# Deep rings for gathered and computed expert tiles, and a new order of GpSimd's gathers and scatters

## The chip, the cores and the metric

The kernel runs on one core of a Trainium2 chip. The metric is the device time of one execution in microseconds (us), from the first to the last instruction with what lies around it; lower is better.

## The reference, cut to what matters

```python
x = L0_attn_x                                     # (1, 2048, 128)
x = x + 0.5 * _L0_ffn_ref(_layernorm(x), ...)     # f = 0
x = x + _L0_attn_ref(_layernorm(x), ...)
x = x + 0.5 * _L0_ffn_ref(_layernorm(x), ...)     # f = 1, the same weights

def _L0_ffn_ref(x, Wr, Wg, Wu, Wd):               # 9 experts, top 2, inner width 352
    probs = softmax(x @ Wr)
    topk_w, topk_idx = top_k(probs, 2)            # weights made to sum to 1
    gate = silu(x @ Wg[e]); hidden = gate * (x @ Wu[e])
    out = sum over the two experts of weight * (hidden @ Wd[e])
```

Each of the 2048 tokens goes to 2 of 9 experts, so 4096 rows of 128 numbers pass through an expert. The block does this twice, with attention between.

## The kernel before, in words

A feed-forward pass first normalizes the tokens, writes them to memory (`xn_dram`), and works out which two experts each token takes. The 4096 rows are sorted by expert into slots of 128, so that one tile of 128 slots has one expert. There is room for 40 tiles; 36 of them (`MAIN_TILES`) are always run, and the last 4 (`LATE`) only when the routing needs them, under a branch on `few`.

For each tile j the expert stage does this:

- GpSimd (POOL) **gathers** the 128 token rows by index into a ring `xg` in SBUF: an indirect DMA, L713 (`gather(j)`).
- TensorE (PE) transposes them (L588), ScalarE (ACT) copies the transpose out of PSUM into `xgT` (L644).
- VectorE (DVE) copies the expert's gate and up weights into `wcur` (L691). PE multiplies (L596, 6 products, 12 records), ACT takes the Silu of the gate (L650), DVE multiplies it with the other half (L684), PE multiplies with the down weights (L605).
- ACT copies the result into a ring `yt` (L660), and POOL **scatters** it by index to `y_dram`, one row per token and choice: an indirect DMA, L718 (`scatter(j)`).

Inside PE's body of tile j stand the gate and up products of tile j + 1, the transpose of tile j + 2 and the down product of tile j, so PE runs about two tiles ahead of the scatter.

Both rings have `RING` = 4 places. POOL's order is written out in `experts_gpsimd`: 4 gathers, then for every j a gather of tile j + 4 and the scatter of tile j, in turn. Because the loop runs the gathers up to `j + RING < MAIN_TILES + 1`, tile 36 is gathered as well, and PE transposes it and ACT copies it (`more=2` for tile 34), though it is only used under the branch. A gather into a used place waits until PE has transposed the tile that lay there (`xgT_ps`). A scatter waits for ACT's copy (`y`). ACT's copy into a used place of `yt` waits until its scatter has landed (`y_out`).

When all scatters have landed, POOL writes `marker` (L741), SyncE loads the rows back (`Y`, in the big buffer `shared`), and DVE, ACT and POOL add them to the tokens (L771, L763, L790). After the first pass come a fold of attention weights on PE, 18 idle products that keep PE running, the layer norm and attention; after the second pass the output is written.

Of the kernel before, what the change touches and what calls it, by code (L numbers as in the profile page):

```python
# [27 lines left out]
F32 = mybir.dt.float32  # L28
# [8 lines left out]
P = 128  # L37
T = 2048
D = 128
# [3 lines left out]
K2 = 2  # L43
SLOT_TILES = (K2 * T + E * (P - 1)) // P
# [4 lines left out]
LN_EPS = 1e-5  # L49

SCORE_SAFE = 60.0
RING = 4
NO_ROW = K2 * T
SECOND, FIRST = 0, 1
ROUND = 1.5 * P * 2.0 ** 23
# [117 lines left out]
def macaron_block(nc, ins, const, rope_cos, rope_sin, attn_w, attn_b, attn_rows, out):  # L173
    with ExitStack() as ctx:
        def sb(name, shape, dt):
            return ctx.enter_context(nc.sbuf_tensor(name, shape, dt))

        def sem(name):
            return ctx.enter_context(nc.semaphore(name))
# [50 lines left out]
        idx = sb("idx", [P, 2, SLOT_TILES], I32)  # L230
        few = sb("few", [P, 1], I32)

        xg = sb("xg", [P, RING, D], F32)
        xgT = sb("xgT", [P, 2, P], F32)
        sg = sb("sg", [P, 2, HC * P], F32)
        hidT = sb("hidT", [P, 2, HC, P], F32)
        wcur = sb("wcur", [P, 2, 2, HC * P], F32)
        yt = sb("yt", [P, RING, D], F32)

        shared = sb("shared", [P, RING_TAKES * TAKE * CH], F32)  # L240
        Y = shared[:, 0:K2 * T].rearrange("p (k i d) -> p k i d", k=K2, d=D)
# [1 line left out]
        temp = shared[:, 0:6 * CH].rearrange("p (a b n) -> p a b n", a=3, b=2)  # L243
        parts = shared[:, 6 * CH:10 * CH].rearrange("p (b a n) -> p b a n", b=2, a=PARTS)
        EXP = shared[:, :].rearrange("p (u n) -> p u n", n=CH)

        cosT = sb("cosT", [P, T], F32)
        sinT = sb("sinT", [P, T], F32)
# [17 lines left out]
        largest = sb("largest", [1, 1], F32)  # L266
        safe = sb("safe", [1, 1], I32)

        smax, snext = yt[:, 0:2, :], yt[:, 2:4, :]
        sparts = xg[:, :, :].rearrange("p (a b) n -> p a b n", b=2)  # L270
# [44 lines left out]
        class FfnSems:  # L315
            def __init__(self, n):
                self.ln = LnSems(n)
                self.xn_out = sem(f"{n}_xn_out")
                self.logits = sem(f"{n}_logits")
                self.top2 = sem(f"{n}_top2")  # L320
                self.exp2 = sem(f"{n}_exp2")
                self.both = sem(f"{n}_both")
                self.ranks = sem(f"{n}_ranks")
                self.woff = sem(f"{n}_woff")
                self.onehot = sem(f"{n}_onehot")
                self.slots = sem(f"{n}_slots")
# [3 lines left out]
                self.xg = [sem(f"{n}_xg{s}") for s in range(RING)]  # L330
# [9 lines left out]
                self.y_out = [sem(f"{n}_y_out{s}") for s in range(RING)]  # L340
# [238 lines left out]
        MAIN_TILES = SLOT_TILES - LATE  # L579
# [3 lines left out]
                                  skip_runtime_bounds_check_because="a comparison's result")  # L583

        def tile_transpose_x(pe, s, j, r):
            pe.wait_ge(s.xg[r % RING], (j - r % RING) * (16 // RING) + 16)

            nc.tensor.transpose(PS[:, 0, 0:P], xg[:, r % RING, :], ident).then_inc(s.xgT_ps, 1)  # L588

# [21 lines left out]
        def experts_tensor(pe, s):  # L611
            pe.wait_ge(s.woff, 1)
            tile_transpose_x(pe, s, 0, 0)
            pe.wait_ge(wexp_in, 5 * 16)
            tile_gate_up(pe, s, 0, 0)
            tile_transpose_x(pe, s, 1, 1)

            def tile(j, r, more=2):

                down = load_offset(mybir.EngineType.PE, 1, j)  # L620
                if more >= 1:
                    tile_gate_up(pe, s, j + 1, r + 1)
                if more >= 2:
                    tile_transpose_x(pe, s, j + 2, r + 2)
                tile_down(pe, s, j, r, down)

            STEP = 2 * RING
            with pe.Fori(0, MAIN_TILES // STEP) as n:
                for r in range(STEP):
                    tile(n * STEP + r, r)  # L630
            for j in range(MAIN_TILES // STEP * STEP, MAIN_TILES):
                tile(j, j % STEP, more=2 if j + 1 < MAIN_TILES else 0)
            with pe.If(load_few(mybir.EngineType.PE) == 0):
                tile_gate_up(pe, s, MAIN_TILES, MAIN_TILES)
                tile_transpose_x(pe, s, MAIN_TILES + 1, MAIN_TILES + 1)
                for j in range(MAIN_TILES, SLOT_TILES):
                    tile(j, j % STEP, more=min(2, SLOT_TILES - 1 - j))

        def experts_scalar(act, s):
            def copy_x(j, r):  # L640
                act.wait_ge(s.xgT_ps, j + 1)
                if not (isinstance(j, int) and j < 2):
                    act.wait_ge(s.up, j - 1)
                nc.scalar.copy(xgT[:, r % 2, :], PS[:, 0, 0:P]).then_inc(s.xgT, 1)  # L644

            def silu(j, r):
                act.wait_ge(s.gate, j + 1)
                if not (isinstance(j, int) and j < 2):
                    act.wait_ge(s.hid, j - 1)
                nc.scalar.activation(sg[:, r % 2, :], PS[:, GATE_BANK[r % 2], 0:HC * P], ACT.Silu).then_inc(s.silu, 1)  # L650

            def tile(j, r, more=2):
                if more >= 1:
                    silu(j + 1, r + 1)
                if more >= 2:
                    copy_x(j + 2, r + 2)
# [3 lines left out]
                nc.scalar.copy(yt[:, r % RING, :], PS[:, Y_BANK[r % 2], 0:D]).then_inc(s.y, 1)  # L660

            copy_x(0, 0)
            silu(0, 0)
            copy_x(1, 1)
            for r in range(RING):
                tile(r, r)
            with act.Fori(1, MAIN_TILES // RING - 1) as n:
                for r in range(RING):
                    tile(n * RING + r, r)
            for j in range(MAIN_TILES - RING, MAIN_TILES):  # L670
                tile(j, j % RING, more=2 if j + 1 < MAIN_TILES else 0)
            act.wait_ge(s.woff, 1)
            with act.If(load_few(mybir.EngineType.Activation) == 0):
                silu(MAIN_TILES, MAIN_TILES)
                copy_x(MAIN_TILES + 1, MAIN_TILES + 1)
                for j in range(MAIN_TILES, SLOT_TILES):
                    tile(j, j % RING, more=min(2, SLOT_TILES - 1 - j))

        def experts_vector(dve, s):
            def mult(j, r):  # L680
# [27 lines left out]
        def experts_gpsimd(pool, s, f):  # L708

            def gather(j):  # L710
                if j >= RING:
                    pool.wait_ge(s.xgT_ps, j - RING + 1)
                nc.gpsimd.indirect_dma_start(xg[:, j % RING, :], None, xn_dram[f], bass.IndirectOffsetOnAxis(idx[:, 0, j:j + 1], 0)  # L713
                                             ).then_inc(s.xg[j % RING], 16)

            def scatter(j):
                pool.wait_ge(s.y, j + 1)
                nc.gpsimd.indirect_dma_start(y_dram[f], bass.IndirectOffsetOnAxis(idx[:, 1, j:j + 1], 0), yt[:, j % RING, :], None,  # L718
                                             bounds_check=NO_ROW - 1, oob_is_err=False).then_inc(s.y_out[j % RING], 16)
# [12 lines left out]
            with pool.If(load_few(mybir.EngineType.Pool) == 0):  # L732
                for j in range(MAIN_TILES + 1, SLOT_TILES):
                    gather(j)
                for j in range(MAIN_TILES, SLOT_TILES):
                    scatter(j)
                for r in range(RING):
                    pool.wait_ge(s.y_out[r], 16 * SLOT_TILES // RING)
            for r in range(RING):
                pool.wait_ge(s.y_out[r], 16 * MAIN_TILES // RING)  # L740
            nc.gpsimd.memset(marker[:, :], 0.0).then_inc(s.y_done, 1)  # L741

        def ffn_sync(sp, s, f):
# [731 lines left out]
```

## Time and profile before

| | |
|---|---|
| time, median of 3 runs | 815.71 us (813.68 to 815.88) |
| the profiled execution: its time | 815.14 us |
| the profiled execution: span from first to last instruction | 813.3 us |
| PE busy / DVE / ACT / POOL, share of the span | 87% / 64% / 69% / 25% |
| gathers, scatters in the profile | 74, 72 |

The two expert stages lie at about 43 to 146 us and 692 to 794 us of the span; attention lies between. An engine that is busy for a quarter of the whole span can still be the one that sets the length of a stage, so the views that count here are those of a stage. The profile gives a DMA that POOL issues as a `DMA_INDIRECT` instruction on POOL; the transfer itself goes on after that instruction has ended, and its time from issue to landing stands apart.

### The profile page before, as it was taken

What the parts mean: (1) busy time and instruction counts of PE and PEld (TensorE: products, weight loads), DVE (VectorE), ACT (ScalarE), POOL (GpSimd) and SP (SyncE); (2) the same over time, 40 slices, a digit from 0 to 9 for tenths busy, and PEclk for the clock granted to TensorE, in tenths of its full rate; (3) what the DMA queues carried; (4) which work ended last, traced back from release to release, by engine and by line L of the source; (5) the groups of instructions that cost most, each with busy time, mean ns of one, the idle gap of its engine ahead of it and who ended that gap; (6) DMA issues with size and microseconds to landing.
All of it is one profiled execution on the core that took longest, in us unless ns stands there. A gap on an engine that the chain in (4) does not pass through costs nothing.

```text
span 813.3 us, 14693 instructions
## 1 busy us (share of the span) xinstructions
PE 710.2 (87%) x4890; PEld 340.6 (42%) x4891; DVE 516.5 (64%) x720; ACT 559.2 (69%) x777; POOL 199.7 (25%) x198
## 2 busy tenths in 40 slices
PE   3499999497899999999999999999999994999980
PEld 1378888143222222222222222222222244788870
DVE  7754444678558766966696678668766956544433
ACT  1223333332799999999999999999999942333332
POOL 5057776356000000000000000000000000677772
PEclk9589999598799999999999999999999996999995
DMA  9511111315210110011001001100100001111114
GB/s 290 202 42 48 46 46 47 123 52 180 69 49 16 41 39 20 24 40 33 10 37 39 27 12 39 39 21 19 39 0 0 1 1 53 38 47 43 49 45 158
DMA packets 23444, 43.23 MB, mean 53 GB/s; under 512 B 4226, under 2 KB 15590, under 8 KB 21936
## 3 DMA queue, kind: packets, MB, share of 16 engines
q1 hardware_dynamic: 17872, 30.90, 11.5%
q0 software_dynamic: 4672, 9.06, 3.9%
q10 hardware_dynamic: 864, 2.82, 0.9%
q8 instruction: 20, 0.33, 0.2%
q14 instruction: 16, 0.13, 0.1%
HBM read 30.89 MB, written 12.32 MB: 53 GB/s over the span
## 4 chain that ended last, share of the span: by engine, by line
PE 56%; issue 13%; DVE 8%; ACT 8%; POOL 7%; DMA 6%; SPq 0%; ACTq 0%; DVEq 0%; POOLq 0%
PE PS L1179 25%; PE PS L1152 18%; ACT shared L1220 7%; POOL xg L713 5%; PE PS L596 3%; DMA xg<-xn_dram,idx 3%; POOL y_dram L718 3%; PE PS L840 3%; PE PS L605 2%; DVE XN L426 1%; DMA shared<-y_dram 1%; DVE X L771 1%; PE PS L546 1%; PE PS L459 1%; PE PS L447 1%
## 5 line engine op out<-in xcount | busy, mean ns | idle before, releaser
L1220 ACT ACTIVATE shared<-PS 128x1024 f32<-128x1024 f32 x480 | 443.5, 1110 | 4.7 <-PE PS L1152 3.4
L1179 PE MATMUL PS<-shared,vslot 128*32 128x512 f32 x1920 | 256.9, 608 | 0.1
L1152 PE MATMUL PS<-qslot,kslot 64*128 64x512 f32 x1024 | 204.8, 464 | 8.3 <-ACT shared L1220 7.6
L1152 PEld LDWEIGHTS PS<-qslot,kslot 64*128 64x128 f32 x1024 | 86.6, 185 | 250.7 <-ACT shared L1220 244.3
L433 POOL TENSOR_SCALAR XN<-X,mv,rstd 128x128 f32<-128x128 f32 x9 | 7.5, 842 | 484.5 <-DVE rstd L422 484.5
L596 PE MATMUL PS<-xgT,wcur 128*128 128x128 f32 x864 | 112.8, 280 | 5.7 <-DVE wcur L691 3.3
L1266 DVE SCALAR_TENSOR_TENSOR XNT<-XNT,cosT 128x2048 f32<-128x2048 f32 x48 | 110.0, 2292 | 1.6
L596 PEld LDWEIGHTS PS<-xgT,wcur 128*128 128x128 f32 x864 | 101.8, 191 | 14.4 <-issue 8.5
L684 DVE TENSOR_TENSOR hidT<-PS,sg 128x384 f32<-128x384 f32 x72 | 40.2, 558 | 101.4 <-PE PS L596 101.4
L713 POOL DMA_INDIRECT xg<-xn_dram,idx x74 | 73.6, 995 | 62.6 <-DVE idx L516 40.6
L1275 DVE STREAM_TRANSPOSE sg<-PS 128x512 f32<-128x512 f32 x16 | 11.5, 717 | 118.7 <-PE PS L1179 118.7
L718 POOL DMA_INDIRECT y_dram<-yt,idx x72 | 75.5, 1049 | 31.3 <-issue 18.3
L650 ACT ACTIVATE sg<-PS 128x384 f32<-128x384 f32 x72 | 35.3, 490 | 47.0 <-PE PS L596 47.0
L1179 PEld LDWEIGHTS PS<-shared,vslot 128*32 128x32 f32 x1920 | 37.9, 108 | 70.2 <-issue 68.6
L644 ACT COPY xgT<-PS 128x128 f32<-128x128 f32 x74 | 19.6, 265 | 63.8 <-PE PS L588 63.8
L605 PE MATMUL PS<-Wd,hidT 128*128 (+1 forms) x432 | 61.2, 278 | 0.0
L605 PEld LDWEIGHTS PS<-Wd,hidT 128*128 128x128 f32 (+1 forms) x432 | 53.6, 190 | 0.2
L1250 DVE TENSOR_SCALAR cosT<-PS 128x1024 f32<-128x1024 f32 x32 | 39.1, 1221 | 12.3 <-PE PS L1152 12.1
L691 DVE COPY wcur<-Wgu 128x704 f32 x76 | 45.4, 599 | 2.0 <-issue 0.7
L447 PE MATMUL PS<-zeros_b 128*128 128x512 bf16 x86 | 28.0, 495 | 19.2 <-POOL X L790 11.3
L660 ACT COPY yt<-PS 128x128 f32<-128x128 f32 x72 | 19.1, 265 | 30.8 <-PE PS L605 30.8
L1264 DVE SCALAR_TENSOR_TENSOR XNT<-cosT 128x2048 f32<-128x2048 f32 x16 | 36.7, 2293 | 0.6
(157 smaller groups left out, 507.5 us busy)
## 6 DMA issues: line engine op xcount, KB each, us to landing
kslot<-k_dram SPq DMA_DIRECT2D x30, 256.0 KB
shared<-y_dram SPq DMA_DIRECT2D x16, 256.0 KB, 5.7
qslot<-q_dram SPq DMA_DIRECT2D x31, 128.0 KB
xn_dram<-XN SPq DMA_DIRECT2D x2, 1024.0 KB, 3.9
k_dram<-shared SPq DMA_DIRECT2D x4, 512.0 KB, 3.1
q_dram<-shared SPq DMA_DIRECT2D x8, 256.0 KB, 2.8
Wgu<-in_L_ffn_Wg SPq DMA_DIRECT2D x1, 1584.0 KB, 9.4
Wgu<-in_L_ffn_Wu SPq DMA_DIRECT2D x1, 1584.0 KB, 13.7
```

The costliest lines, as they stand in the source:

```text
L596: last = nc.tensor.matmul(PS[:, bank, n * P:(n + 1) * P], wcur[:, r % 2, half, n * P:(n + 1) * P], xgT[:, r % 2, :], start=True, stop=True)
L605: last = nc.tensor.matmul(PS[:, Y_BANK[r % 2], 0:D], hidT[0:w, r % 2, n, :], wd[0:w, bass.ds(off + n * D, D)], start=(n == 0), stop=(n == ...
L684: nc.vector.tensor_tensor(hidT[:, r % 2, :, :].rearrange("p n t -> p (n t)"), PS[:, UP_BANK[r % 2], 0:HC * P], sg[:, r % 2, :], ALU.mult). ...
L691: nc.vector.tensor_copy(wcur[:, r % 2, :, 0:F], w[:, bass.ds(off, 2 * F)].rearrange("p (g n) -> p g n", g=2)).then_inc(s.wcur, 1)
L713: nc.gpsimd.indirect_dma_start(xg[:, j % RING, :], None, xn_dram[f], bass.IndirectOffsetOnAxis(idx[:, 0, j:j + 1], 0)).then_inc(s.xg[j % R ...
L718: nc.gpsimd.indirect_dma_start(y_dram[f], bass.IndirectOffsetOnAxis(idx[:, 1, j:j + 1], 0), yt[:, j % RING, :], None, bounds_check=NO_ROW ...
L1152: last = nc.tensor.matmul(PS[:, TAKE * (t % BUFS) + j, :], kslot[rows, r, kt * P:(kt + 1) * P].bitcast(F32R), qslot[rows, r, c_ // RG * CH ...
L1179: last = nc.tensor.matmul(PS[32 * c_:32 * c_ + 32, V_BANK[r], :], weights, powers, start=(at == 0), stop=(at == NT - 1))
L1220: nc.scalar.activation(EXP[:, u:u + TAKE, :], PS[:, b:b + TAKE, :], ACT.Exp, scale=LN2).then_inc(exped, 1)
L1250: nc.vector.tensor_scalar(U[:, k * TAKE * CH:(k + 1) * TAKE * CH], PS[:, b:b + TAKE, :].rearrange("p b n -> p (b n)"), LOWEST, None, ALU.m ...
L1264: step(4, nc.vector.scalar_tensor_tensor(EV, U, HORNER[4], U, ALU.add, ALU.mult))
L1266: step(8 - k, nc.vector.scalar_tensor_tensor(EV, EV, HORNER[k], U, ALU.add, ALU.mult))
```

## The change

Both rings get 16 places and move into `shared`, which is idle in this stage. The order on POOL becomes: 6 gathers ahead, then 10 turns of scatter, gather, gather, scatter, gather, and then the 16 scatters that are left. Tile 36 is no longer gathered, transposed and copied outside the branch. Since there are still 4 semaphores for gathers in flight and 4 for scatters (`FLIGHT`), each gather now also waits until the gather four before it has landed, and each scatter until the scatter four before it has landed. ACT's copies no longer stand in a loop but are written out for all 36 tiles; PE's loop body has 16 tiles where it had 8. The scratch tiles of attention's rarely taken branch, which lay in the old rings, move into `wcur`.

```diff
-RING = 4
+RING = 16
+FLIGHT = 4
+AHEAD = 6
...
-        xg = sb("xg", [P, RING, D], F32)
-        yt = sb("yt", [P, RING, D], F32)
+        xg = shared[:, 0:RING * D].rearrange("p (r d) -> p r d", d=D)
+        yt = shared[:, K2 * T:K2 * T + RING * D].rearrange("p (r d) -> p r d", d=D)
...
 def tile_transpose_x(pe, s, j, r):
-            pe.wait_ge(s.xg[r % RING], (j - r % RING) * (16 // RING) + 16)
+            pe.wait_ge(s.xg[r % FLIGHT], (j - r % FLIGHT) * (16 // FLIGHT) + 16)
...
 # experts_tensor
-            STEP = 2 * RING
-            with pe.Fori(0, MAIN_TILES // STEP) as n:
+            with pe.Fori(0, MAIN_TILES // RING) as n:
...
-                tile(j, j % STEP, more=2 if j + 1 < MAIN_TILES else 0)
+                tile(j, j % RING, more=min(2, MAIN_TILES - 1 - j))
...
 # experts_scalar, tile
                 act.wait_ge(s.y_ps, j + 1)
-                if not (isinstance(j, int) and j < RING):
-                    act.wait_ge(s.y_out[r % RING], (j - r) * (16 // RING))
+                if j >= RING:
+                    act.wait_ge(s.y_out[j % FLIGHT], 16 * ((j - RING) // FLIGHT + 1))
...
 # experts_gpsimd
             def gather(j):
                 if j >= RING:
                     pool.wait_ge(s.xgT_ps, j - RING + 1)
+                if j >= FLIGHT:
+                    pool.wait_ge(s.xg[j % FLIGHT], 16 * (j // FLIGHT))
...
             def scatter(j):
                 pool.wait_ge(s.y, j + 1)
+                if j >= FLIGHT:
+                    pool.wait_ge(s.y_out[j % FLIGHT], 16 * (j // FLIGHT))
...
-            for j in range(RING):
+            for j in range(AHEAD):
                 gather(j)
             pool.wait_ge(s.idx, 2)
-            for j in range(MAIN_TILES):
-                if j + RING < MAIN_TILES + 1:
-                    gather(j + RING)
-                scatter(j)
+            turns = (MAIN_TILES - AHEAD) // 3
+            for k in range(turns):
+                scatter(2 * k)
+                gather(AHEAD + 3 * k)
+                gather(AHEAD + 3 * k + 1)
+                scatter(2 * k + 1)
+                gather(AHEAD + 3 * k + 2)
+            for j in range(2 * turns, MAIN_TILES):
+                scatter(j)
```

What POOL issues at the start of the first expert stage, before (names: `xg` the gather ring, `yt` the ring of results, `f0_xg0` and its like the landings of gathers, `f0_xgT_ps` PE's transposes, `f0_y` ACT's copies, `f0_y_out0` and its like the landings of scatters; L713 a gather, L718 a scatter):

```order
L713 DMA xg<-xn_dram0,idx 128x128 [waits f0_xn_out,f0_idx]
L713 DMA xg<-xn_dram0,idx 128x128 x3
L713 DMA xg<-xn_dram0,idx 128x128 [waits f0_xgT_ps,f0_idx]
L718 DMA y_dram0<-yt,idx 4096x128 [waits f0_y]
L713 DMA xg<-xn_dram0,idx 128x128 [waits f0_xgT_ps]
L718 DMA y_dram0<-yt,idx 4096x128 [waits f0_y]
```

The same place on POOL after the change (both rings now show as `shared`; L721 is a gather, L728 a scatter):

```order
L721 DMA shared<-xn_dram0,idx 128x128 [waits f0_xn_out,f0_idx]
L721 DMA shared<-xn_dram0,idx 128x128 x3
L721 DMA shared<-xn_dram0,idx 128x128 [waits f0_xg0]
L721 DMA shared<-xn_dram0,idx 128x128 [waits f0_xg1]
L728 DMA y_dram0<-shared,idx 4096x128 [waits f0_y,f0_idx]
L721 DMA shared<-xn_dram0,idx 128x128 [waits f0_xg2]
L721 DMA shared<-xn_dram0,idx 128x128 [waits f0_xg3]
L728 DMA y_dram0<-shared,idx 4096x128 [waits f0_y]
L721 DMA shared<-xn_dram0,idx 128x128 [waits f0_xg0]
```

Before the first scatter there now stand 6 gathers where there were 5, and from there on 3 gathers go with 2 scatters where they went one for one.

The end of POOL's part of the stage before, from its last gathers to the branch on `few`:

```order
L718 DMA y_dram0<-yt,idx 4096x128 [waits f0_y]
L713 DMA xg<-xn_dram0,idx 128x128 [waits f0_xgT_ps]
L718 DMA y_dram0<-yt,idx 4096x128 [waits f0_y] x4
L582 TENSOR_LOAD few [waits f0_woff]
L732 COMPARE_AND_BRANCH
```

And POOL's last gathers after the change, with the first of the 16 scatters that follow them:

```order
L721 DMA shared<-xn_dram0,idx 128x128 [waits f0_xg1,f0_xgT_ps]
L721 DMA shared<-xn_dram0,idx 128x128 [waits f0_xg2,f0_xgT_ps]
L728 DMA y_dram0<-shared,idx 4096x128 [waits f0_y_out3,f0_y]
L721 DMA shared<-xn_dram0,idx 128x128 [waits f0_xg3,f0_xgT_ps]
L728 DMA y_dram0<-shared,idx 4096x128 [waits f0_y_out0,f0_y]
L728 DMA y_dram0<-shared,idx 4096x128 [waits f0_y_out1,f0_y]
```

The last gather, which was tile 36's and stood four scatters from the end, is now tile 35's and stands 16 scatters from the end; scatters from the fifth on and gathers from the seventeenth on have two waits where they had one.

## Rows read from the trace of the kernel before

**Rows 1.** The chain that ended last, shares of the span by engine.
```profile
PE 56%; issue 13%; DVE 8%; ACT 8%; POOL 7%; DMA 6%; SPq 0%; ACTq 0%; DVEq 0%; POOLq 0%
```

**Rows 2.** Costliest groups: line engine op xcount | busy us, mean ns | idle before, releaser.
```profile
L713 POOL DMA_INDIRECT xg<-xn_dram,idx x74 | 73.6, 995 | 62.6 <-DVE idx L516 40.6
L718 POOL DMA_INDIRECT y_dram<-yt,idx x72 | 75.5, 1049 | 31.3 <-issue 18.3
```

**Rows 3.** Timeline of POOL, start of stage 1: start us, us, instruction [idle before].
```profile
48.79 0.94 POOL L713 DMA_INDIRECT xg<-xn_dram,idx  x1 [0.30 <-issue]
52.83 1.02 POOL L718 DMA_INDIRECT y_dram<-yt,idx  x1 [3.09 <-ACT yt L660]
54.15 0.98 POOL L713 DMA_INDIRECT xg<-xn_dram,idx  x1 [0.30 <-issue]
55.43 1.01 POOL L718 DMA_INDIRECT y_dram<-yt,idx  x1 [0.30 <-issue]
```

**Rows 4.** Busy time by stretch, stage 1: PE, PEld, DVE, ACT, POOL, PEclk, DMA, GB/s.
```profile
53.00:140.00 87.00, 80.84 (x628) 73.29 (x626) 39.28 (x68) 33.68 (x99) 67.07 (x66) 1.00 0.16 47
```

**Rows 5.** Timeline of PE, stage 1: a body, the third after it, and a transpose that waits.
```profile
51.54 1.51 PE L596 MATMUL PS<-xgT,wcur 128*128 128x128 f32 x12
...
58.00 1.58 PE L596 MATMUL PS<-xgT,wcur 128*128 128x128 f32 x12
...
105.11 0.33 PE L588 MATMUL PS<-cst,xg 128*128 128x128 f32 x1 [0.54 <-DMA xg<-xn_dram,idx]
```

**Rows 6.** Timeline of POOL, end of stage 1.
```profile
136.12 1.14 POOL L713 DMA_INDIRECT xg<-xn_dram,idx  x1 [0.30 <-issue]
137.56 1.01 POOL L718 DMA_INDIRECT y_dram<-yt,idx  x1 [0.30 <-issue]
138.88 1.00 POOL L718 DMA_INDIRECT y_dram<-yt,idx  x1 [0.30 <-issue]
142.17 0.98 POOL L718 DMA_INDIRECT y_dram<-yt,idx  x1 [2.29 <-ACT yt L660]
143.46 0.98 POOL L718 DMA_INDIRECT y_dram<-yt,idx  x1 [0.30 <-issue]
```

**Rows 7.** Timeline of POOL, stage 2: first scatter, last gather, last three scatters.
```profile
700.97 1.02 POOL L718 DMA_INDIRECT y_dram<-yt,idx  x1 [3.09 <-ACT yt L660]
...
785.03 0.97 POOL L713 DMA_INDIRECT xg<-xn_dram,idx  x1 [0.30 <-issue]
...
787.62 1.01 POOL L718 DMA_INDIRECT y_dram<-yt,idx  x1 [0.30 <-issue]
790.69 0.98 POOL L718 DMA_INDIRECT y_dram<-yt,idx  x1 [2.06 <-ACT yt L660]
791.98 0.98 POOL L718 DMA_INDIRECT y_dram<-yt,idx  x1 [0.30 <-issue]
```

**Rows 8.** ACT's copy of tile 0 and PE's late transpose of tile 36, timeline.
```profile
51.74 0.27 ACT L660 COPY yt<-PS 128x128 f32<-128x128 f32 x1 [0.41 <-PE PS L605]
...
140.08 0.33 PE L588 MATMUL PS<-cst,xg 128*128 128x128 f32 x1 [1.21 <-DMA xg<-xn_dram,idx]
```

**Rows 9.** Line 718 in 61 to 62 us: POOL, and its sequencer POOLq (ns; start).
```profile
L718 POOL DMA_INDIRECT y_dram<-yt,idx x1: 1012/1012/1012, 60.9 to 60.9; - x1
L718 POOLq MOVE  x1: 29/29/29, 61.2 to 61.2; - x1
```

**Rows 10.** Timeline of POOL in attention's preparation.
```profile
177.18 1.27 POOL L970 TENSOR_TENSOR shared<-shared 128x512 f32<-128x512 f32 x1 [0.73 <-ACT shared L904]
178.42 1.26 POOL L968 TENSOR_TENSOR shared<-shared 128x512 f32<-128x512 f32 x1
```

**Rows 11.** Issue to landing, us min/median/max: line 713, then line 718.
```profile
DMA to landing us min/median/max: 2.5/2.6/3.9
DMA to landing us min/median/max: 2.1/2.3/3.5
```

**Rows 12.** Busy time by stretch, just before the idle products, columns as in rows 4.
```profile
153.00:156.00 3.00, 0.00 (x0) 0.00 (x0) 2.95 (x10) 2.90 (x9) 1.74 (x3) 0.50 0.90 302
```

More of the change, by code:

```diff
@@ L267, in macaron_block @@
         safe = sb("safe", [1, 1], I32)
-        smax, snext = yt[:, 0:2, :], yt[:, 2:4, :]
-        sparts = xg[:, :, :].rearrange("p (a b) n -> p a b n", b=2)
+        spare = wcur[:, :, :, :].rearrange("p a b n -> p (a b n)").rearrange("p (r n) -> p r n", n=P)
+        smax, snext = spare[:, 0:2, :], spare[:, 2:4, :]
+        sparts = spare[:, 4:8, :].rearrange("p (a b) n -> p a b n", b=2)
         zeros32 = sb("zeros32", [PARTS * H, P], F32)
@@ L329, in __init__ @@
                 self.z = sem(f"{n}_z")
-                self.xg = [sem(f"{n}_xg{s}") for s in range(RING)]
+                self.xg = [sem(f"{n}_xg{s}") for s in range(FLIGHT)]
                 self.xgT_ps = sem(f"{n}_xgT_ps")
@@ L339, in __init__ @@
                 self.y = sem(f"{n}_y")
-                self.y_out = [sem(f"{n}_y_out{s}") for s in range(RING)]
+                self.y_out = [sem(f"{n}_y_out{s}") for s in range(FLIGHT)]
                 self.y_done = sem(f"{n}_y_done")
@@ L625, in tile @@
                 tile_down(pe, s, j, r, down)
-            STEP = 2 * RING
-            with pe.Fori(0, MAIN_TILES // STEP) as n:
-                for r in range(STEP):
-                    tile(n * STEP + r, r)
-            for j in range(MAIN_TILES // STEP * STEP, MAIN_TILES):
-                tile(j, j % STEP, more=2 if j + 1 < MAIN_TILES else 0)
+            with pe.Fori(0, MAIN_TILES // RING) as n:
+                for r in range(RING):
+                    tile(n * RING + r, r)
+            for j in range(MAIN_TILES // RING * RING, MAIN_TILES):
+                tile(j, j % RING, more=min(2, MAIN_TILES - 1 - j))
             with pe.If(load_few(mybir.EngineType.PE) == 0):
+                tile_transpose_x(pe, s, MAIN_TILES, MAIN_TILES)
                 tile_gate_up(pe, s, MAIN_TILES, MAIN_TILES)
@@ L636, in experts_tensor @@
                 for j in range(MAIN_TILES, SLOT_TILES):
-                    tile(j, j % STEP, more=min(2, SLOT_TILES - 1 - j))
+                    tile(j, j % RING, more=min(2, SLOT_TILES - 1 - j))
         def experts_scalar(act, s):
@@ L650, in silu, with tile @@
                 nc.scalar.activation(sg[:, r % 2, :], PS[:, GATE_BANK[r % 2], 0:HC * P], ACT.Silu).then_inc(s.silu, 1)
-            def tile(j, r, more=2):
+            def tile(j, more=2):
                 if more >= 1:
-                    silu(j + 1, r + 1)
+                    silu(j + 1, j + 1)
                 if more >= 2:
-                    copy_x(j + 2, r + 2)
+                    copy_x(j + 2, j + 2)
                 act.wait_ge(s.y_ps, j + 1)
-                if not (isinstance(j, int) and j < RING):
-                    act.wait_ge(s.y_out[r % RING], (j - r) * (16 // RING))
-                nc.scalar.copy(yt[:, r % RING, :], PS[:, Y_BANK[r % 2], 0:D]).then_inc(s.y, 1)
+                if j >= RING:
+                    act.wait_ge(s.y_out[j % FLIGHT], 16 * ((j - RING) // FLIGHT + 1))
+                nc.scalar.copy(yt[:, j % RING, :], PS[:, Y_BANK[j % 2], 0:D]).then_inc(s.y, 1)
             copy_x(0, 0)
@@ L664, in experts_scalar @@
             copy_x(1, 1)
[L665 to L671, printed above, removed]
+            for j in range(MAIN_TILES):
+                tile(j, more=min(2, MAIN_TILES - 1 - j))
             act.wait_ge(s.woff, 1)
             with act.If(load_few(mybir.EngineType.Activation) == 0):
+                copy_x(MAIN_TILES, MAIN_TILES)
                 silu(MAIN_TILES, MAIN_TILES)
@@ L676, in experts_scalar @@
                 for j in range(MAIN_TILES, SLOT_TILES):
-                    tile(j, j % RING, more=min(2, SLOT_TILES - 1 - j))
+                    tile(j, more=min(2, SLOT_TILES - 1 - j))
         def experts_vector(dve, s):
@@ L712, in gather @@
                     pool.wait_ge(s.xgT_ps, j - RING + 1)
+                if j >= FLIGHT:
+                    pool.wait_ge(s.xg[j % FLIGHT], 16 * (j // FLIGHT))
                 nc.gpsimd.indirect_dma_start(xg[:, j % RING, :], None, xn_dram[f], bass.IndirectOffsetOnAxis(idx[:, 0, j:j + 1], 0)
[L714 removed]
+                                             ).then_inc(s.xg[j % FLIGHT], 16)
             def scatter(j):
                 pool.wait_ge(s.y, j + 1)
+                if j >= FLIGHT:
+                    pool.wait_ge(s.y_out[j % FLIGHT], 16 * (j // FLIGHT))
                 nc.gpsimd.indirect_dma_start(y_dram[f], bass.IndirectOffsetOnAxis(idx[:, 1, j:j + 1], 0), yt[:, j % RING, :], None,
[L719 removed]
+                                             bounds_check=NO_ROW - 1, oob_is_err=False).then_inc(s.y_out[j % FLIGHT], 16)
             pool.wait_ge(s.idx, 1)
             pool.wait_ge(s.xn_out, 16)
[L723 removed]
+            for j in range(AHEAD):
                 gather(j)
             pool.wait_ge(s.idx, 2)
[L726 to L729 removed]
+            turns = (MAIN_TILES - AHEAD) // 3
[6 more added lines that the diff above has]
+            for j in range(2 * turns, MAIN_TILES):
                 scatter(j)
@@ L732, in experts_gpsimd @@
             with pool.If(load_few(mybir.EngineType.Pool) == 0):
-                for j in range(MAIN_TILES + 1, SLOT_TILES):
+                for j in range(MAIN_TILES, SLOT_TILES):
                     gather(j)
@@ L736, in experts_gpsimd @@
                     scatter(j)
[L737 to L740, printed above, removed]
+                for r in range(FLIGHT):
+                    pool.wait_ge(s.y_out[r], 16 * SLOT_TILES // FLIGHT)
+            for r in range(FLIGHT):
+                pool.wait_ge(s.y_out[r], 16 * MAIN_TILES // FLIGHT)
             nc.gpsimd.memset(marker[:, :], 0.0).then_inc(s.y_done, 1)
```

## The prediction

> **What bounds the kernel now.** I read the shares of the chain first, then the costliest groups, then the timelines of POOL and PE inside one expert stage. The chain puts only 7% on POOL and 6% on DMA [rows 1], and POOL's two groups take 149.1 us of 813.3 together, 73.6 for the gathers and 75.5 for the scatters [rows 2]. That looks small until it is set against the two stages alone. In stage 1, from 53 to 140 us, POOL runs 66 instructions that are busy for 67.07 of 87.00 us [rows 4], and in front of each of them stands a gap of 0.30 us that no semaphore ended [rows 3, 6]. 66 times 0.30 is 19.8, and 67.07 + 19.8 = 86.9: **POOL is full** from the first scatter to the 34th, and what the page calls idle is its pitch. A gather costs a slot of 1.28 us (54.15 to 55.43), a scatter one of 1.32 (52.83 to 54.15) [rows 3].
>
> PE looks busy too, 80.84 of 87.00 us [rows 4], but its records overlap. While the first gathers last, three of its tile bodies take 58.00 - 51.54 = 6.46 us, 2.15 each; later it stands before a transpose because a gather has not landed [rows 5]. A gather and a scatter take POOL 2.60 us. So PE needs 2.15 a tile, POOL 2.60, and the tile rate is POOL's.
>
> At both ends of the stage POOL does stand still: 3.09 us before the first scatter, for ACT's copy of tile 0 [rows 3], and 2.29 us before the 35th, for the copy of tile 34 [rows 6]. The second pause has an odd cause: PE's body of tile 34 holds the transpose of tile 36, whose gather was issued at 136.12 [rows 6], and PE waited for it until 140.08 [rows 8], with the down product of tile 34 behind it.
>
> **The change part by part.** The number of scatters stays 36 a stage, the gathers go from 37 to 36, and each still costs its slot. The new order therefore cannot bring POOL to PE's rate. What it can do is remove POOL's idle time, and that I count for one stage.
>
> *One gather less.* Tile 36's slot goes, and on PE and ACT one transpose and one copy, which lie beside POOL's work: worth nothing by themselves.
>
> *One more gather before the first scatter.* The fifth gather ended at 49.73 [rows 3]; the sixth now takes 0.30 + 0.97 and is done by 51.0, inside the pause up to 52.83, which stays where it is because it ends with tile 0. Its slot later on is saved. Its new wait is for a gather issued 4 x 1.28 = 5.1 us before, against a longest landing of 3.9 [rows 11].
>
> *The rest of the order.* From the first scatter, POOL has 30 gathers and 36 scatters: again 66 instructions, where the 66 from 52.83 to the end of the 34th scatter were 32 and 34. The old ones took 138.88 + 1.00 + 0.30 - 52.83 = 87.35 us, 1.32 each, which includes the longer ones among them. Two scatters in place of two gathers add 2 x 0.04 = 0.08. If POOL never waits, the last scatter ends at 52.83 + 87.35 + 0.08 - 0.30 = 139.96. Before it ended at 143.46 + 0.98 = 144.44 [rows 6]: 4.48 us earlier.
>
> *Does POOL wait?* Turn k begins at about 52.83 + 6.6k. Tile 2k's result is there at 52.01 + 4.3k (first copy at 51.74 + 0.27 [rows 8], 2.15 a tile), so only the first scatter waits. The last gather is POOL's 50th instruction from 52.83, issued at 52.83 + 49 x 1.32 = 117.5 and landed 2.6 later [rows 11], at 120.1; PE asks for it in the body of tile 33, near 52.01 + 33 x 2.15 - 1 = 122. So PE is hardly held up, and copies its last tile near 127.3. The last scatter is issued near 139, some 11 us after that: PE could slow to (138.2 - 52.0) / 35 = 2.46 us a tile, its loop's new length and ACT's written-out code included, before the end moved.
>
> *Waits on landings.* In the tail of 16 scatters, one waits for that four places before, 4 x 1.32 = 5.3 us ago; the longest landing is 3.5 [rows 11]. For gathers the distance is at least 4 x 1.28 + 2 x 1.32 = 7.8 us. ACT's wait for a place in a ring of 16 is for a scatter that lies several slots back, and ACT has PE's 11 us to spare.
>
> *The waits as instructions.* Scatters from the fifth (32) and gathers from the seventeenth (20) get a second wait: 52 a stage, 104 in all. No row of a gather or scatter with two waits exists, so I bound it. Above: an instruction of its own on POOL's sequencer costs what the MOVE ahead of each scatter does, 29 ns [rows 9], or 104 x 0.029 = 3.0 us. Below: nothing, since the MOVE of 61.2 ran while the scatter of 60.90 was still busy and a gather lay between, and the gap before a scatter, which has a MOVE, is the same 0.30 as before a gather, which has none [rows 3, 9]. Also an addition on POOL with two waits began at 178.42 right at the end of the one before, 177.18 + 1.27 [rows 10]. A gain has no reason. I take nothing: the sequencer runs ahead of a full engine. By the Trainium skill, Advanced Engine Details and Errata, section Network/Comms, reading a semaphore from the sequencer takes 50 to 100 ns; an estimate from that page, with every second wait exposed, is 5.2 to 10.4 us, and the sum would then be 811.6 to 816.8 instead of 806.4.
>
> *The second stage* in the same way: 66 instructions from 700.97 to 787.62 + 1.01 + 0.30 take 87.96 us; the new end is 700.97 + 87.96 + 0.08 - 0.30 = 788.71 against 791.98 + 0.98 = 792.96 [rows 7]: 4.25 earlier.
>
> *What follows the stage* starts with POOL's marker once the last scatter has landed, and moves along. PE is idle longer after stage 1, but its granted clock was already 0.50, the level of 1.2 GHz, before the idle products began [rows 12], so it has no clock to lose. The rings' new place costs nothing: nobody uses `shared` between the one-hot products and the loading back of the rows.
>
> **Sum:** 815.14 - 4.48 - 4.25 = **806.4 us**. The execution that I count from lies 0.57 under the median of the three runs, 815.71, and inside their range. The nearest ends: if no instruction is longer than its slot, a stage takes 30 x 1.28 + 36 x 1.32 = 85.9 us, ends at 138.4 and 786.6, and the time is 802.7; with 29 ns for each second wait it is 809.4.
>
> **Rivals.**
>
> *PE sets the rate once gathers run ahead.* Then tile 35 is copied at 52.01 + 35 x 2.15 = 127.3 and scattered by 0.82 + 0.98 later, at 129.1, and likewise 15 us sooner in stage 2: about 784 us. For it speaks that PE waits for gathers now [rows 5]. Against it: from 52.83 POOL would have 76 us for 66 slots of 1.28 or more, 84.5. The Trainium skill, Perfetto Trace Analysis, section Optimization Strategies under DMA performance, puts the goal as keeping the Matmul engine supplied; by that rule the stage shortens to PE's rate, and here the trace disagrees, since POOL's slots alone exceed it.
>
> *The second wait breaks the running ahead* (slower). If POOL's sequencer only looks at a second wait once the engine is free, each such instruction starts like one that finds POOL idle: the first scatter began 52.83 - 52.01 = 0.82 us after its copy [rows 3, 8], against a gap of 0.30. 104 x 0.52 = 54 us more, less the 8.7 won: 860. It decides in favour of slower from 8.7 / 104 = 84 ns a wait. The MOVE and the two-wait addition speak against it [rows 9, 10].
>
> *Waits partly exposed, or slots that grow.* At 30 to 80 ns a wait, between the MOVE's length and the point where nothing is won, or 24 to 63 ns more on each of 132 slots, 809.5 to 814.7 is left: little or no gain. The gaps of 0.30 that never vary speak against it, the longer instructions among them (the mean scatter is 1.05 us, its usual length 1.01 [rows 2, 3]) leave room for it.
>
> *The change does not act.* If POOL's pauses stayed, because the last scatters again waited for ACT, the time would be 815. The order of the instructions rules out the cause, since no gather stands in the tail any more.
>
> **How the numbers follow.** Forecast, 802.7 to 809.4: 0.83. PE's rate, 784: 0.02. Exposed waits or grown slots, 809.4 to 815: 0.09, half of it still faster by the bound below. No effect, 815: 0.02. Slower by the broken running ahead: 0.04. A measurement of this kernel tells 0.3%, 2.4 us, from no change: faster means under 813.3. That gives 0.89 faster, 0.07 the same, 0.04 slower. Prediction 806.4; the range runs from 802.5 to 810.5, the forecast's own ends with a little of the spread of the three runs.
>
> **What would show it.** Right: POOL's 66 instructions from the first scatter on with gaps of 0.30 throughout, 72 gathers, no pause before the last two scatters, PE's bodies at 2.15 to 2.2 us with hardly a wait for `xg`, the last copy of `yt` some 10 us before the last scatter, and POOL's marker 4.5 us earlier after stage 1 and 8.7 after stage 2. Wrong: gaps above 0.30 before scatters and gathers with two waits; waits of POOL on `y_out` or `xg` in the tail; a slot that has grown; or PE slower than 2.46 us a tile, with POOL waiting for `yt`.

## The result, and the profile after

The changed kernel takes **812.09 us** (median of 9 runs, 810.38 to 812.5); the kernel before, over 9 runs beside it, 815.77. The ratio is 0.9951, 95% interval 0.9934 to 0.9968: faster by half a percent, where 806.4 was forecast with a range that ended at 810.5. The profiled execution is one of 812.09 us with a span of 810.2, to be set against 815.14 and 813.3.

The groups of POOL's two DMA instructions and of VectorE's weight copy, after (columns as in [rows 2]):

```profile
L721 POOL DMA_INDIRECT shared<-xn_dram,idx x72 | 76.3, 1059 | 62.5 <-DVE idx L524 41.2 <-issue 14.0 <-DMA shared<-xn_dram,idx 4.0
L728 POOL DMA_INDIRECT y_dram<-shared,idx x72 | 75.9, 1054 | 25.7 <-issue 14.3 <-ACT shared L669 4.4 <-DMA y_dram<-shared,idx 4.3
L696 DVE COPY wcur<-Wgu 128x704 f32 x76 | 40.4, 533 | 0.7 <-issue 0.7
```

The same copies before, for which no row stood ahead of the prediction:

```profile
L691 DVE COPY wcur<-Wgu 128x704 f32 x76 | 45.4, 599 | 2.0 <-issue 0.7
```

Two gathers fewer, as written, but the mean gather grew from 995 to 1059 ns [rows 2], so that 72 cost more than 74 did. And VectorE's 76 copies became 5.0 us shorter in total, 45.4 to 40.4. POOL's DMA instructions grew by 72 x 0.064 + 72 x 0.005 = 5.0 us. That the two sums are alike is the first hint.

POOL at the start of stage 1 and at its end, after (timeline, columns as in [rows 3]; between them three copies of VectorE, and ACT's last copy into the result ring):

```profile
52.79 1.02 POOL L728 DMA_INDIRECT y_dram<-shared,idx  x1 [1.91 <-ACT shared L669]
...
57.81 0.53 DVE L696 COPY wcur<-Wgu 128x704 f32 x1
57.97 1.22 POOL L721 DMA_INDIRECT shared<-xn_dram,idx  x1 [0.30 <-issue]
...
65.16 0.97 POOL L721 DMA_INDIRECT shared<-xn_dram,idx  x1 [0.30 <-issue]
66.34 0.53 DVE L696 COPY wcur<-Wgu 128x704 f32 x1
66.43 1.32 POOL L728 DMA_INDIRECT y_dram<-shared,idx  x1 [0.31 <-issue]
68.06 1.06 POOL L721 DMA_INDIRECT shared<-xn_dram,idx  x1 [0.30 <-issue]
68.47 0.53 DVE L696 COPY wcur<-Wgu 128x704 f32 x1
...
127.70 0.27 ACT L669 COPY shared<-PS 128x128 f32<-128x128 f32 x1 [0.73 <-PE PS L613]
128.87 0.98 POOL L728 DMA_INDIRECT y_dram<-shared,idx  x1 [0.30 <-issue]
...
141.74 0.98 POOL L728 DMA_INDIRECT y_dram<-shared,idx  x1 [0.31 <-issue]
144.03 0.10 POOL L755 MEMSET marker<- 128x1 f32 x1 [1.31 <-DMA y_dram<-shared,idx]
```

The structure is the predicted one. From the first scatter on the gap is 0.30 throughout, with one wait or two; the pause before the first scatter has shrunk to 1.91 us, the one before the 35th is gone [rows 6]; PE's last tile is copied at 127.97, and 11 scatters of 0.98 us each still follow. What differs is the length of the instructions while tiles run: in stage 1, 27 gathers and scatters last over 1.06 us, before it was 11 (stage 2: 25 and 11). From the first scatter to the end of the last, gap included, the 66 instructions of POOL take 141.74 + 0.98 + 0.30 - 52.79 = 90.23 us, in stage 2 90.13, where 87.43 and 88.04 were counted on.

### The profile page after: what moved, and what is told of

Read it like the earlier page. It is cut to its first block, busy times and chain, and to the rows that moved or that the text cites. A ratio compares the mean times of both kernels' runs of the same rounds, so it can differ in the third digit from the quotient of the medians.

```text
span 810.2 us, 14647 instructions
## 1 busy us (share of the span) xinstructions
PE 694.5 (86%) x4888; PEld 336.5 (42%) x4889; DVE 511.3 (63%) x720; ACT 558.7 (69%) x775; POOL 202.7 (25%) x196
## 4 chain that ended last, share of the span: by engine, by line
PE 61%; issue 9%; ACT 8%; DVE 7%; DMA 7%; POOL 7%; SPq 0%; ACTq 0%; POOLq 0%; DVEq 0%
PE PS L1193 25%; PE PS L1166 18%; ACT shared L1234 7%; PE PS L604 6%; POOL y_dram L728 4%; DMA shared<-xn_dram,idx 3%; PE PS L613 3%; PE PS L854 3%; POOL shared L721 2%; DVE XN L434 1%; DMA shared<-y_dram 1%; PE PS L455 1%; DMA y_dram<-shared,idx 1%; PE PS L554 1%; DVE X L785 1%
## 5 line engine op out<-in xcount | busy, mean ns | idle before, releaser
L604 PE MATMUL PS<-xgT,wcur 128*128 128x128 f32 x864 | 110.3, 277 | 2.6 <-ACT xgT L652 1.3
L721 POOL DMA_INDIRECT shared<-xn_dram,idx x72 | 76.3, 1059 | 62.5 <-DVE idx L524 41.2
L728 POOL DMA_INDIRECT y_dram<-shared,idx x72 | 75.9, 1054 | 25.7 <-issue 14.3
L652 ACT COPY xgT<-PS 128x128 f32<-128x128 f32 x72 | 19.1, 265 | 47.1 <-PE PS L596 47.1
L696 DVE COPY wcur<-Wgu 128x704 f32 x76 | 40.4, 533 | 0.7 <-issue 0.7
L669 ACT COPY shared<-PS 128x128 f32<-128x128 f32 x72 | 19.2, 266 | 31.0 <-PE PS L613 31.0
L777 ACT ACTIVATE shared<-shared,wts 128x128 f32<-128x128 f32 x32 | 11.0, 393 | 42.1 <-DMA shared<-y_dram 41.9
```

Source lines behind the costliest of these rows:

```text
L604: last = nc.tensor.matmul(PS[:, bank, n * P:(n + 1) * P], wcur[:, r % 2, half, n * P:(n + 1) * P], xgT[:, r % 2, :], start=True, stop=True)
L696: nc.vector.tensor_copy(wcur[:, r % 2, :, 0:F], w[:, bass.ds(off, 2 * F)].rearrange("p (g n) -> p g n", g=2)).then_inc(s.wcur, 1)
```

## The experiments

Theories, as they stood after the result. **L**: VectorE's weight copy and a GpSimd DMA instruction block each other; before, POOL set PE's pace and VectorE was the one that waited; at PE's own pace POOL loses. **M**: POOL's instructions grow because more transfers are under way or because PE, ACT and VectorE do more per us.

### 1. Only the form of the weight copy

```diff
-nc.vector.tensor_copy(wcur[...], src).then_inc(s.wcur, 1)
+nc.vector.tensor_tensor(wcur[...], src, src, ALU.max).then_inc(s.wcur, 1)
```

> The changed kernel, with VectorE's weight copy made a maximum of the weights with themselves: the same bytes and the same result, in another form of instruction that will be longer than the copy's 0.53 us, I expect about 0.8. Theory L (the weight copy in its fast form and a GpSimd DMA instruction block each other, and at PE's faster pace GpSimd is the one that loses): the gathers and scatters of 1.1 to 1.35 us go, the 66 POOL instructions from the first scatter of a stage take about 85.5 us as against 90.2 and 90.1, and the time falls by 8 to 10 us to 802 to 804. Theory M (POOL's instructions grow because more transfers are under way, or because PE, ACT and VectorE are simply busier per us): VectorE is now busier still, so the long instructions stay and the time is 812, or above it. The Trainium skill, SBUF — State Buffer, section Who interferes with whom, says that a VectorE copy in a mode with two ports and GpSimd exclude each other, and that an instruction with two SBUF inputs contends only with GpSimd's reads: theory L by that page.

Measured: 815.62 us, ratio to the kernel before 0.9996 (0.9976 to 1.0017), not 802 to 804. L missed its number, and M's (812 or above) was met. VectorE and POOL in stage 1 of that run:

```profile
58.56 0.89 DVE L697 TENSOR_TENSOR wcur<-Wgu 128x704 f32 x1
58.92 1.39 POOL L722 DMA_INDIRECT shared<-xn_dram,idx  x1 [0.30 <-issue]
60.61 1.02 POOL L729 DMA_INDIRECT y_dram<-shared,idx  x1 [0.30 <-issue]
60.69 0.89 DVE L697 TENSOR_TENSOR wcur<-Wgu 128x704 f32 x1
```

The gather that begins while the instruction runs lasts 1.39; the scatter that has it from 0.08 after its own start to 0.97 keeps its 1.02. The two stages are like these rows: 31 POOL instructions from the first scatter on last over 1.06 us, and each of them begins while the instruction runs. So the other form was no cure and no clean control: it blocks too, but only near the start of POOL's instruction. The Trainium skill, SBUF — State Buffer, section Who interferes with whom, says that an instruction with two SBUF inputs contends with GpSimd's reads alone. These rows fit it, though none of them shows that what POOL does at that moment is a read; I had not carried the sentence through to the time.

### 2. The same in the kernel before

> The kernel before, with VectorE's weight copy made the maximum of the weights with themselves. Theory L: the few long POOL instructions of before go, 66 take about 85.5 us as against 87.4 and 88.0, 2 to 2.5 us a stage; the longer weight instruction (0.8 us in place of 0.53 to 0.68) lies beside POOL's pitch of 2.6. Time 810 to 812, so most of what the changed kernel wins is there without its order. Theory M: 815 to 816.

Measured: 820.27, ratio 1.0058 (1.0036 to 1.0081), slower, which neither L (810 to 812) nor M (815 to 816) had. The mean scatter rose to 1107 ns, and 16 and 20 gathers and scatters a stage last over 1.06 us, where it was 11 and 11. It is the same finding: a VectorE instruction of 0.89 us with two inputs meets the start of POOL's more often than one of 0.53.

### 3. The weight copies on ScalarE

```diff
+            def copy_weights(j):
+                if j >= 2: act.wait_ge(s.up, j - 1)
+                off = load_offset(mybir.EngineType.Activation, 0, j)
+                nc.scalar.copy(wcur[:, j % 2, :, 0:F], w[:, bass.ds(off, 2 * F)]...).then_inc(s.wcur, 1)
...
             # at the end of tile(j)
+                if more >= 3: copy_weights(j + 3)
```

(Shortened; VectorE's copies go, and ACT makes those of the first three tiles ahead of its tiles.)

> The changed kernel with the weight copies on ScalarE instead of VectorE (each after the copy of the tile three earlier). Theory L: no long gathers or scatters are left, 66 POOL instructions in about 85 us, time 801 to 804. ACT gets some 0.7 us more per tile, 1.03 to about 1.75 of the 2.15 that PE takes; if PE slows to 2.3 us a tile POOL still hides it. Theory M: nothing about transfers or PE's pace has changed, so the instructions stay long and the time stays at 810 to 813.

Measured: **803.31**, ratio 0.9853 (0.9823 to 0.9884). The groups of POOL in that run:

```profile
L731 POOL DMA_INDIRECT shared<-xn_dram,idx x72 | 69.6, 967 | 62.7 <-DVE idx L524 41.3
L738 POOL DMA_INDIRECT y_dram<-shared,idx x72 | 72.0, 1001 | 26.5 <-issue 14.6
```

One instruction over 1.06 us is left in each stage, the first gather, and the 66 take 85.04 and 85.03 us. Transfers and order are those of the changed kernel, and PE is no slower (2.11 us from one copied result to the next, against 2.17), so M falls: what made POOL's instructions long was VectorE's copy.

### 4. The rings, but one gather to one scatter

```diff
+            for j in range(MAIN_TILES):      # in place of the turns and the 16 scatters
+                scatter(j)
+                if AHEAD + j < MAIN_TILES: gather(AHEAD + j)
```

> The changed kernel with its rings and its 6 gathers ahead, but then one scatter and one gather in turn. The POOL instructions are the same 66 a stage. Theory L: POOL paces PE again at 2.6 us a tile, the weight copy falls at the same phase of a gather and scatter as before the change, VectorE is the one that waits (copies of 0.6 to 0.7 us), the 66 instructions take about 87.5 us, and since the last tile's gather is only six scatters from the end the stage ends at most 1 us later than POOL alone would: 806 to 808, faster than the changed kernel. Theory M by transfers under way: six gathers ahead are still more than before, some long instructions stay, 809 to 812. If instead three to two is what won the time, it is slower than the changed kernel, 813 to 816.

Measured: **805.82**, ratio 0.9884 (0.9853 to 0.9914), 0.2 below L's 806 to 808, and 6.3 us below the changed kernel. POOL's groups and the weight copies:

```profile
L728 POOL DMA_INDIRECT y_dram<-shared,idx x72 | 76.0, 1056 | 25.9 <-issue 19.5 <-ACT shared L669 6.4
L721 POOL DMA_INDIRECT shared<-xn_dram,idx x72 | 72.2, 1003 | 62.6 <-DVE idx L524 41.2 <-issue 19.5 <-ACT shared L669 1.2
L696 DVE COPY wcur<-Wgu 128x704 f32 x76 | 43.8, 579 | 1.8 <-issue 0.7
```

The 66 take 88.42 and 88.13 us (87.5 was expected), with 14 long ones a stage, and the copies average 579 ns: VectorE does part of the waiting again. The price is small: one gap of 0.50 us before the 35th scatter, PE being late with its last tiles.

### 5. The kernel before, without tile 36

```diff
-                if j + RING < MAIN_TILES + 1:
+                if j + RING < MAIN_TILES:
                     gather(j + RING)
```

and likewise PE's transpose and ACT's copy of tile 36 only under the branch.

> The kernel before, with its rings of 4 and its order, only without the gather, transpose and copy of tile 36 outside the branch. If the order and the deep rings made the gain, this is worth next to nothing, 815. If the late transpose of tile 36 and its slot on POOL were a good part of it: the scatter of tile 34 no longer waits for that gather, the last scatter ends 1.3 to 2 us earlier in each stage, 812 to 813, as much as the whole change.

Measured: 811.65, ratio 0.9947 (0.9927 to 0.9968): as much as the whole change, with the old rings and the old order. From the first scatter to the last scatter's end a stage takes 89.75 and 90.19 us, where the kernel before took 144.44 - 52.83 = 91.61 and 91.99 [rows 3, 6, 7]. (The profiled execution took 816.0 us, and most of what it has over the median lies between the stages: 558.5 us from the marker of the first to the first scatter of the second, where the kernel before has 555.0.) The pauses are still there, in two pieces:

```profile
136.57 1.03 POOL L720 DMA_INDIRECT y_dram<-yt,idx  x1 [0.30 <-issue]
138.72 0.99 POOL L720 DMA_INDIRECT y_dram<-yt,idx  x1 [1.12 <-ACT yt L661]
140.78 0.98 POOL L720 DMA_INDIRECT y_dram<-yt,idx  x1 [1.07 <-ACT yt L661]
```

So the 1.8 us a stage are mostly tile 36's slot of 1.28; one pause of 2.29 and a gap of 0.30 became 1.12 + 1.07. The prediction's cause of that pause, tile 36's late gather, is only part of it: without tile 36, POOL still waits for ACT's last copies.

### 6 to 8. Extra VectorE copies in the tail of scatters

After the last product of the tiles, VectorE makes 16 copies that nothing reads, one after the other:

```diff
+            dve.wait_ge(s.hid, MAIN_TILES)
+            for _ in range(16):
+                chain(dve, nc.vector.tensor_copy(dst, src))   # 704 columns between SBUF tiles
```

> The changed kernel with 16 more VectorE copies of 704 columns between SBUF tiles, in the form of the weight copy, after the last tile's product: they write a tile that nothing reads, while GpSimd issues its left-over scatters and PE, ACT and VectorE have no more tiles. In the changed kernel the scatters of this tail take 0.98 us. Theory L: they grow where a copy lies on them, to between 1.1 and 1.4 us, for the 10 us or so that 16 copies last; each stage ends 1.5 to 3 us later and the time is 815 to 818. Theory M (GpSimd's instructions grow with transfers under way or with PE's and ACT's work): the tail has neither gathers nor products, so the scatters stay at 0.98 and the time at 812.

> The same 16 extra copies, but of 705 columns read in one row and written in three rows of 235, the control to the run before. By the Trainium skill, Advanced Engine Details and Errata, section 2x-2p Requirements, a copy whose outermost sizes are odd on one side and differ from the other does not use the second pair of ports; if that holds the copy takes some 0.8 us instead of 0.53. Theory L: no scatter of the tail grows, 0.98 us throughout, time 812 as the changed kernel. If any VectorE traffic in SBUF delays GpSimd, the scatters grow as in the run before, over more time, 817 or more.

Measured: 811.60 (ratio 0.9952, 0.9930 to 0.9974) and 811.35 (0.9952, 0.9929 to 0.9974). The odd copies cost nothing, as expected, but neither did the fast ones: **L as I had put it fell**, and the time and the scatters came out as M, which number 3 had ruled out, had them. From the run with fast copies:

```profile
127.19 10.13 DVE L711 COPY V<-Wgu 128x704 f32<-128x704 f32 x16
128.98 0.99 POOL L733 DMA_INDIRECT y_dram<-shared,idx  x1 [0.30 <-issue]
130.28 0.98 POOL L733 DMA_INDIRECT y_dram<-shared,idx  x1 [0.30 <-issue]
```

All scatters beside them kept 0.98 or 0.99; instead the fast copies lasted 0.60 us on average and not 0.53, and 16 of them with their gaps took 10.13 us, 0.63 each, close to half of the scatters' pitch of 1.29. They had fallen in step with POOL, and VectorE waited.

The rows of the changed kernel say more when each POOL instruction is set against the copies on it. The gather of 57.97 has a copy on it until 58.34, 0.37 after its start, and is 0.25 longer than 0.97: it wanted something at 0.12. The scatter of 66.43: copy until 66.87, 0.44 in, 0.31 over its usual 1.01: 0.13. The gather of 68.06: copy until 69.00, 0.94 in, 0.09 longer: 0.85. The other rows agree: of the 132 POOL instructions from the first scatter on in both stages, 49 last over 1.06 us, and each of them has a copy on it that begins before the start and ends 0.2 us or more after it, or that lies over 0.55 to 0.92. Of the other 83 only five have such a copy: four of 1.06 us, and one where the copy itself was longer. The kernel before, timeline of POOL and VectorE, shows the other side:

```profile
59.62 0.97 POOL L713 DMA_INDIRECT xg<-xn_dram,idx  x1 [0.30 <-issue]
60.25 0.68 DVE L691 COPY wcur<-Wgu 128x704 f32 x1
60.90 1.01 POOL L718 DMA_INDIRECT y_dram<-yt,idx  x1 [0.31 <-issue]
```

The copy begins 0.63 into the gather, which keeps its length, and the copy itself lasts 0.15 longer. In the two stages of the kernel before, 39 of the 72 copies after the first two of a stage wait like this; they begin 0.54 to 0.82 us after the start of a gather or scatter, last 0.55 to 0.77 us, and end 1.29 to 1.31 us after a gather's start or 1.36 to 1.37 after a scatter's. In the changed kernel 5 of 72 wait. Hence **theory P**, with two moments. (It says that a copy waits when it comes a little after a moment; by these rows the waiting copies come ahead of the second one.) To test it, eight fast copies alternate with eight odd ones, so that they cannot fall in half-step:

> The changed kernel with 16 extra VectorE copies in the tail of scatters as in the two runs before it, but now in turn one of 704 columns (0.53 us) and one of 705 in the odd form (0.89 us), so that the fast ones come some 1.6 us apart and drift against the scatters' 1.29. Theory P (a GpSimd DMA instruction needs the ports that it shares with a fast VectorE copy only at two moments, about 0.13 and about 0.88 us after its start; a copy that holds them then makes it wait until the copy ends, and a copy that comes a little after a moment waits itself; the back-to-back copies fell in step with the scatters, one copy to half a pitch, and so cost them nothing): three to five of the eight fast copies of a stage begin between 0.40 us before and 0.06 us before a scatter, or 0.40 to 0.55 after its start, and that scatter takes 1.05 to 1.3 us; every other scatter stays at 0.98. A stage ends some 0.5 to 1 us later. If the tail is free of the effect for another reason (no gathers, no products), all scatters of the tail stay at 0.98.

Measured, one execution: 814.04. POOL and VectorE in the tail of stage 1:

```profile
130.36 0.53 DVE L711 COPY V<-Wgu 128x704 f32<-128x704 f32 x1
130.56 1.19 POOL L736 DMA_INDIRECT y_dram<-shared,idx  x1 [0.30 <-issue]
130.92 0.89 DVE L714 COPY V<-Wgu 128x705 f32<-128x705 f32 x1
131.84 0.53 DVE L711 COPY V<-Wgu 128x704 f32<-128x704 f32 x1
132.05 1.18 POOL L736 DMA_INDIRECT y_dram<-shared,idx  x1 [0.30 <-issue]
132.40 0.89 DVE L714 COPY V<-Wgu 128x705 f32<-128x705 f32 x1
...
139.46 0.98 POOL L736 DMA_INDIRECT y_dram<-shared,idx  x1 [0.30 <-issue]
```

Seven scatters of this tail grow, and seven in stage 2, six of them each time by 0.20, each with a fast copy on it until 0.32 to 0.34 after its start; the seventh has one until 0.21 and grows by 0.08. Both give a moment at 0.12 to 0.14. The odd copies, which lie over the second moment of the same scatters, cost nothing. The count was more than three to five: the copies fell in step again, at a phase at which this time POOL waits, every time. Scatters without a copy stay at 0.98.

### 9. One for one, without VectorE's copies

Number 4's order in number 3's kernel.

> The changed kernel with all weight copies on ScalarE (the run of 803.3 us), but one scatter and one gather in turn after the 6 gathers ahead. With no VectorE copy in the way, theory P gives the same 85.0 us for the 66 POOL instructions of a stage in either order. PE follows POOL's pace here and its last tile comes late, as in the one-for-one run before (a gap of 0.50 us before the 35th scatter): 803 to 805. If three to two is worth something by itself once the copies are gone: 807 or more.

Measured: 805.35 (803.14 to 807.69), ratio 0.9889 (0.9854 to 0.9925), between the two outcomes that were named. The interval overlaps number 3's (0.9823 to 0.9884). The 66 take 86.13 and 85.95 us, not the expected 85.0, with a gap of 0.70 and 0.51 before the 35th scatter. That is 1 us a stage more than in number 3; whether three to two is worth anything in time without the copies, these intervals don't tell. Nor do they show that moving the copies won anything in this order: number 4, one for one with the copies on VectorE, took 805.82.

### 10. A version faster than both kernels

Number 3, with the first two tiles' copies still on VectorE and `AHEAD = 7` (9 turns, then two gathers, then 18 scatters).

> The changed kernel with the weight copies of all tiles but the first two on ScalarE, and 7 gathers ahead instead of 6. Against the kernel with all copies on ScalarE (803.3): the first scatter of a stage comes 0.8 us earlier, since VectorE makes the first two copies, and one more gather of 1.25 us lies in the pause before it. Theory L: 65 POOL instructions of 1.29 us from the first scatter on, both stages 2 us shorter, 799 to 800. If ScalarE's added work delays PE enough that the last scatters wait for results: 802 to 805.

Measured: **798.60**, ratio 0.9793 (0.9754 to 0.9832), the lowest time of the kernels here, a little under the expected 799 to 800; the interval just touches number 3's. 65 instructions from the first scatter take 83.7 us a stage. The seventh gather ends 0.74 us before the first scatter. The first scatter itself did not come 0.8 us sooner as expected: it is issued at 53.63 where number 3's was at 53.64, 9.65 us after the first gather as against 10.14.

## Why the prediction was wrong, step by step

- *POOL is full and paces PE; the rate of tiles cannot reach PE's.* Right: after the change PE runs ahead, finishes at 128 us, and the stage ends with POOL all the same. The rival of 784 us fell for the reason given.
- *Pauses and tile 36's slot are what there is to win.* Right as a list, and leaving tile 36 out is by itself worth the whole measured gain (number 5). That its late gather makes the second pause was only half right: without it 1.12 and 1.07 us of waiting stay.
- *The second waits cost nothing.* Right: the gap is 0.30 with two waits, and the tail's scatters, all with two, have a pitch of 1.29. The prediction's estimate of 5.2 to 10.4 us, worked out from the Trainium skill, Advanced Engine Details and Errata, section Network/Comms, does not show in these rows.
- *No waits on landings, no clock to lose.* Right: from the first scatter to the last the longest gap is 0.31, and between 150 and 155 us, before the idle products, the granted clock is 0.50 as in [rows 12]. From the marker of stage 1 to the first scatter of stage 2 it is 699.10 - 144.03 = 555.07 us, before 700.97 - 146.00 = 554.97.
- **"If POOL never waits, the last scatter ends at 139.96"** failed, by the term in it that took the old slots with the longer ones among them at 1.32 each. They measured 90.23 / 66 = 1.37 in both stages: 142.72 instead of 139.96, 2.8 us late, and 2.1 in stage 2. Together 4.9, and 806.4 + 4.9 = 811.3; the 0.8 left over to 812.09 lies behind the second marker, where the span has 810.2 - 790.3 = 19.9 us after and had 19.0 before. Its cause stays open; it need not be the order, since the run with the odd copies (number 7), the same kernel up to there but for the tail, has 19.1.
- The rival *slots that grow* named 24 to 63 ns more on each and got a chance of 0.09. The measured growth, 42 and 32 ns, lies inside that, but by where the band was set: the rival named no cause. Its chance was too small because I treated the longer instructions as noise that would stay the same. All but the first gather of a stage had a cause that the trace of before already showed: the weight copy on it. Had I asked who else changes rhythm when PE stops following POOL, the answer was VectorE. The Trainium skill, SBUF — State Buffer, section Who interferes with whom, has the rule: a copy between SBUF tiles in the mode with two ports and a GpSimd instruction exclude each other, and the one that issues first has the shared pair for its whole length. The runs agree that they hold each other up, with one difference: here a POOL DMA instruction of about 1 us is held up only by a copy that lies over a moment about 0.13 us after its start or over one at some 0.85 to 0.9, and not by one between.

Why VectorE waited before and POOL after: in step with POOL, a copy tends to come at one phase, such as 0.63 into a gather, and pays 0.15 itself; at PE's own pace of 2.13 us against slots of 1.28 and 1.32, copies drift over all phases and meet the moments at which POOL pays up to 0.34. Numbers 3, 4 and 8 show that copies are the cause and that phase decides who pays; that the old order's phase is a stable one is argued from the 39 copies that waited, not shown by itself. Why there are two such moments in POOL's instruction stays open.

## What to carry to other kernels

When the limit is one engine that issues a fixed number of instructions, another order can only win its idle time: count that, and look whether a single wasted step holds much of it. A new order also changes the rhythm of the engines that are not the limit; before taking a mean duration over, ask which of its longer cases come from another engine, and whether that engine will now come at another phase. Loosening a lockstep is not free: here one for one with deep rings beat three to two by 6 us. Moving the interfering copy to an engine that does not interfere won 9 us in the order three to two; in the order one for one no gain is shown.

## What the runs showed of the hardware that was not expected

- A POOL indirect DMA of 128 rows (0.94 to 1.02 us) is delayed by a fast VectorE copy between SBUF tiles (704 columns, 0.53 us) at two moments only, about 0.13 and 0.85 to 0.9 us after its start, until the copy ends; a copy that begins 0.54 to 0.82 us after that start waits itself, 0.02 to 0.24 us.
- A copy of 705 columns in a form with odd outer sizes that differ (0.89 us) delays no scatter of the tail; the weight copy on ScalarE (0.78 us) delays neither gathers nor scatters; the maximum of two SBUF inputs (0.89 us) delays them at the first moment only.
- Streams of copies and DMA instructions fall in step: 0.63 us a copy against a pitch of 1.29 with no delay to POOL, and 1.48 against 1.48 with 0.20 on six scatters in a row.
